# Expert tiles of two and of one granule of 128 rows in turn, placed by one-hot products

**Trace summary.** How to read it: one execution, slowest core, us unless ns; L and a number is a source line. 1 busy time by engine, 2 the same in 40 slices (tenths; PEclk the granted TensorE clock), 3 DMA queues, 4 the chain that set the end, 5 groups by cost and what they waited for, 6 DMA issues and landing times.

```text
span 4069.5 us, 59584 instructions; the slowest of 8 cores (4061.6 to 4069.5 us)
## 1 busy us (share of the span) xinstructions
PE 3839.5 (94%) x23284; PEld 2340.7 (58%) x23284; DVE 1868.4 (46%) x2283; ACT 1611.6 (40%) x1943; POOL 459.1 (11%) x349
## 2 busy tenths in 40 slices
PE   5789999999989999999869999999999999999998
PEld 3434443544435443444456777778777787778775
DVE  1333233442334333442235666556655656556554
ACT  2234222432234222441224545555454545555453
POOL 0010000020002000030030000000000222222221
PEclk8799999999999999999879999999999999999999
DMA  6312332452313332222347555566555665665553
GB/s 202 114 52 104 114 111 76 89 129 98 118 49 109 121 107 93 77 100 95 122 43 215 201 193 199 191 217 207 205 198 205 211 207 197 207 227 198 202 191 114
DMA packets 98183, 601.10 MB, mean 148 GB/s; under 512 B 17633, under 2 KB 18801, under 8 KB 31346
## 3 DMA queue, kind: packets, MB, share of 16 engines
q1 hardware_dynamic: 57376, 386.46, 28.3%
q0 software_dynamic: 38944, 209.78, 15.6%
q10 hardware_dynamic: 1586, 1.06, 0.1%
HBM read 587.78 MB, written 24.15 MB: 150 GB/s over the span
## 4 chain that ended last, share of the span: by engine, by line
PE 89%; issue 3%; DVE 3%; ACT 2%; DMA 2%; SPq 0%; DVEq 0%; ACTq 0%; POOL 0%; POOLq 0%
PE pb L837 22%; PE pb L838 21%; PE pb L839 21%; PE pb L1054 5%; PE pb L1058 5%; PE pb L1053 5%; PE pb L1008 1%; PE pb L891 1%; ACT RING L1730 1%; PE pb L805 1%; PE pb L780 1%; PE pb L889 1%; DMA STG<-ewt 1%; PE pb L980 1%; PE pb L896 1%
## 5 line engine op out<-in xcount | busy, mean ns | idle before, releaser
L837 PE MATMUL pb<-HN,RING 128*128 128x256 bf16 (+1 forms) x4864 | 1438.8, 296 | 33.7 <-DVE GT L1530 20.3
L838 PE MATMUL pb<-HN,RING 128*128 128x256 bf16 (+1 forms) x4864 | 1438.8, 296 | 7.3 <-issue 7.3
L839 PE MATMUL pb<-HN,RING 128*128 128x256 bf16 (+1 forms) x4864 | 1438.9, 296 | 0.0
L1309 DVE TENSOR_TENSOR RING<-STG,RING 128x2048 bf16<-128x2048 f32 x324 | 754.4, 2329 | 852.4 <-ACT RING L1730 851.0
L1730 ACT CAST RING<-STG 128x2048 bf16<-128x2048 f32 x324 | 614.3, 1896 | 878.0 <-PE pb L839 601.5
L837 PEld LDWEIGHTS pb<-HN,RING 128*128 128x128 bf16 x4864 | 478.8, 98 | 206.4 <-issue 44.4
L839 PEld LDWEIGHTS pb<-HN,RING 128*128 128x128 bf16 x4864 | 477.0, 98 | 174.2 <-issue 9.9
L838 PEld LDWEIGHTS pb<-HN,RING 128*128 128x128 bf16 x4864 | 476.9, 98 | 162.7 <-issue 2.3
L1309 DVE TENSOR_TENSOR RING<-HTM,RING 128x2048 bf16<-128x2048 f32 x180 | 411.4, 2292 | 321.2 <-ACT RING L1730 321.2
L837 PE MATMUL pb<-RING,MID 128*128 128x512 bf16 x1040 | 400.0, 385 | 10.3 <-DVE MID L1353 10.3
L838 PE MATMUL pb<-RING,MID 128*128 128x512 bf16 x1040 | 399.2, 384 | 0.0
(11 more groups left out here) (214 smaller groups left out, 2980.5 us busy)
## 6 DMA issues: line engine op xcount, KB each, us to landing
STG<-wall SPq DMA_DIRECT2D x144, 1024.0 KB, 5.0
HTM<-ewt SPq DMA_DIRECT2D x96, 1024.0 KB, 5.0
STG<-ewt SPq DMA_DIRECT2D x96, 1024.0 KB, 5.0
STG<-hpfm SPq DMA_DIRECT2D x8, 1024.0 KB, 7.6
Z<-h_tm POOLq DMA_DIRECT2D x16, 512.0 KB, 7.6
STG<-hfm SPq DMA_DIRECT2D x8, 1024.0 KB, 5.3
HTM<-h_tm SPq DMA_DIRECT2D x16, 512.0 KB, 9.7
yscr<-Z POOLq DMA_DIRECT2D x16, 512.0 KB, 5.5
```

Of the source, the lines that this page charges most:

```text
L837: e.matmul(out, lh, xh, start=first, stop=False)
L838: e.matmul(out, lh, xl, start=False, stop=False)
L839: return e.matmul(out, ll, xh, start=False, stop=last)
L1309: e.tensor_sub(k.W_LO[b % 4], staged(k, b), k.W_HI[b % 4]).then_inc(k.dve_wlo, 1)
```

**Timings so far.**

| what | value |
|---|---|
| time, median of 3 | 4079.24 us |
| the profiled execution's own time | 4071.09 us |
| its span, slowest core | 4069.5 us |
| TensorE busy | 3839.5 us (94%) |
| VectorE busy | 1868.4 us (46%) |
| ScalarE busy | 1611.6 us (40%) |
| GpSimd busy | 459.1 us (11%) |
| DMA | 601.10 MB, mean 148 GB/s |
| chain that ended last | TensorE 89% |

**Computes.**

```python
# x: (4, 4096, 1024) float32
a = layernorm(x + attn_block(x))        # gated causal conv + decay attention, projection, MLP
ids = argmin(dist2(rms_norm(a), centroids))          # one of 8 experts for each token
for e in range(8):                      # xn = rms_norm(a)
    h = xn @ up_w[e]                    # (1024, 4096)
    p, g = split(h, 2)
    y = (p * silu(g)) @ down_w[e]       # (2048, 1024)
    out = where(ids == e, y, out)
result = layernorm(a + (out + a))
```

**Patch.** There are still 15 tiles, but those of even number hold two granules of 128 rows and those of odd number hold one: 8 x 2 + 7 = 23 granules where there were 30. Pairs of granules of one expert go to the wide tiles; an expert's odd granule goes to a narrow tile, or to a wide one that is left. The expert of every tile is known only at run time, so all weight loads are indirect, issued by GpSimd, and begin once the places are computed. The places and the token numbers are computed on the chip by comparisons on VectorE and 16 small matmuls with one-hot matrices; the tables in DRAM and their scatters are gone. A narrow tile has the tokens as the stationary operand and 256 columns of weights as the moving one; its gated product is then transposed on TensorE before the down product.

```diff
-B = 256
-NT3 = NE + NOV
+NT3 = 15
+N2 = 8
+NGR = 23
+def nc(m):
+    return 2 - m % 2
+def cc(m):
+    return m + (m + 1) // 2
+def place(m, c):
+    return m + c if m % 2 == 0 else 2 * N2 + m // 2
...
-def pool_route_a(e, k, G, bound):
-    e.wait_ge(k.dve_rt, rt(G, 13))
...
-    e.indirect_dma_start(out=k.slot_a, out_offset=bass.IndirectOffsetOnAxis(
-        ap=k.SLA[:, G:G + 1], axis=0), in_=k.TOK[:, G:G + 1], in_offset=None,
-        bounds_check=bound, oob_is_err=False).then_inc(k.st_rta, 16)
...
     n = K_END * m + j
     wait_st3_free(e, k, n)
-    i = m - NE
+    if n == 0:
+        e.wait_ge(k.dve_ov, OV_END)
     e.indirect_dma_start(out=k.ST3[n % 4], out_offset=None, in_=k.ewt,
-                         in_offset=bass.IndirectOffsetOnAxis(ap=k.WIDX[:, i:i + 1], axis=0),
+                         in_offset=bass.IndirectOffsetOnAxis(ap=k.WIDX[:, m:m + 1], axis=0),
                          element_offset=j * 128 * 2048).then_inc(k.ld_dyn[n % 4], 16)
...
+def pe_id(e, k):
+    e.wait_ge(k.dve_ov, OV_IDP)
+    e.wait_ge(k.dve_row, 16)
+    for G in range(16):
+        mm = e.matmul(k.PB[5][:, 0:2 * NGR], k.OHR[:, G * 128:(G + 1) * 128],
+                      k.IDP[:, G * 2 * NGR:(G + 1) * 2 * NGR], start=(G == 0), stop=(G == 15))
+    mm.then_inc(k.pe_id, 1)
...
+    if nc(m) == 1:
+        out = k.PB[j % 2][:, 0:256]
         for kk in range(NCH):
+            xs = slice(kk * 128, (kk + 1) * 128)
+            sl = slice(kk * 256, (kk + 1) * 256)
+            mm = pe_three(e, out, xh[:, xs], xl[:, xs], wh[:, sl], wl[:, sl],
+                          kk == 0, kk == NCH - 1)
...
+def pe_trm(e, k, m, j):
+    n = 16 * m + j
+    e.wait_ge(k.dve_gate, n + 1)
+    if j >= 2:
+        e.wait_ge(k.dve_fmlo, n - 1)
+    e.transpose(k.PB[2 + j % 2][:, 0:128], k.GG[j % 2][:, 0:128], k.IDT).then_inc(k.pe_trm, 1)
...
     for m in range(NT3):
         for j in range(16):
             dve_wlo(e, k, NB1 + K_END * m + j + 3)
             if m and j == 0:
                 dve_z3(e, k, m - 1)
-            dve_up(e, k, m, j)
+            dve_gate(e, k, m, j)
+            if nc(m) == 2:
+                dve_fmlo(e, k, m, j)
+            elif j:
+                dve_fmlo(e, k, m, j - 1)
             if m and j == 2:
                 dve_y3(e, k, m - 1)
```

More of the change, by code:

```diff
@@ L25 @@
 EPS_L2 = 1e-8
-B = 256
-NC3 = B // 128
-NOV = (T - NE) // B
-NT3 = NE + NOV
-HUGE = 1 << 17
+NT3 = 15
+N2 = 8
+NGR = 23
+NTH = 16
 SENTINEL = 1 << 20
-LOADS_SETUP = 26
+OV_IDP, OV_IDS, OV_END = 29, 33, 43
+LOADS_SETUP = 27
 _NC_CACHE = {}
@@ L85, in rt, with of_ring @@
 def rt(G, step):
-    return 13 * G + step
+    return 12 * G + step
+def nc(m):
[4 more added lines that the diff above has]
+    return m + c if m % 2 == 0 else 2 * N2 + m // 2
+def of_ring(m):
+    return sum(nc(i) for i in range(m % 3, m, 3))
 def n_dec(t, half, c):
@@ L277, in _declare_consts @@
         cols[:, 2:10] = np.arange(8, 0, -1)
-        cols[:, 10:18] = np.arange(8)
-        cols[:, 18:18 + NOV] = B * np.arange(1, NOV + 1)
-        cols[:, 32:32 + NOV] = np.arange(NOV)
+        cols[:, 10:26] = 128 * np.arange(NTH)
+        cols[:, 26:34] = 2 * np.arange(1, 9)
+        cols[:, 34:34 + NGR] = np.arange(NGR)
+        first = np.array([place(m, 0) for m in range(NT3)])
+        cols[:, 64:64 + NT3] = first
+        cols[:, 80:80 + NT3] = first // 2
+        cols[:, 96:104] = np.arange(8)
         low = (np.arange(8)[None, :] < np.arange(8)[:, None]).astype(f32)
-        cols[:, 48:112] = low.reshape(1, 64)
+        cols[:, 128:192] = low.reshape(1, 64)
         self.COLS_I = ic("c_cols", cols)
-        self.TOK_I = ic("c_tok", (p[:, None] + 128 * np.arange(16)[None, :]).astype(np.int32))
-        self.SENT_I = ic("c_sent", np.full((max(NE, NOV) * B, 1), SENTINEL, np.int32))
+        self.IOTA_I = ic("c_iota", np.broadcast_to(p.astype(f32), (128, 128)))
+        tok = p[:, None] + 128 * np.arange(16)[None, :] + 1
+        self.TOK_I = ic("c_tok", np.concatenate([tok // 16, tok % 16], axis=1).astype(f32))
     def _declare_sbuf(self):
@@ L337, in _declare_sbuf @@
         self.TIEW = self.COLS[:, 2:10]
[L338 to L343, removed]
+        self.THR = self.COLS[:, 10:26]
+        self.TWOS = self.COLS[:, 26:34]
+        self.PLACES = self.COLS[:, 34:34 + NGR]
+        self.FIRST = self.COLS[:, 64:64 + NT3]
+        self.PAIRS = self.COLS[:, 80:80 + NT3]
+        self.IOTA8 = self.COLS[:, 96:104]
+        self.LOWER = self.COLS[:, 128:192]
+        self.IOTA = sb("IOTA", 128)
+        self.TOKA = sb("TOKA", 32)
+        sm = sb("SMALL", 896)
         off = [0]
@@ L369, in _declare_sbuf @@
         self.RT8 = small(8)
[L370 to L375, removed]
+        self.RANK, self.GRAN, self.ROW = small(16), small(16), small(16)
+        self.RT16 = small(16)
+        self.QG, self.TE, self.OE, self.PBASE, self.OBASE = (small(8), small(8), small(8),
+                                                             small(8), small(8))
+        self.TT, self.T8 = small(1), small(1)
+        self.PO, self.PM, self.DEL, self.PEND, self.EO = (small(8), small(8), small(8), small(8),
+                                                          small(8))
+        self.TKP, self.TKE, self.TKD, self.PL = small(16), small(16), small(16), small(16)
+        self.IDF, self.IDE = small(NGR), small(NGR)
+        self.EXA, self.EXB, self.EXV = small(NT3), small(NT3), small(NT3)
         self.SS4, self.MS4, self.SQ4, self.R4 = small(2), small(2), small(2), small(2)
@@ L379, in _declare_sbuf @@
         self.VE3, self.SQV3, self.RV3 = small(2), small(2), small(2)
-        assert off[0] <= 640, off[0]
+        assert off[0] <= 896, off[0]
         si = sb("SMALLI", 64, I32)
-        self.SLA, self.SLB = si[:, 0:16], si[:, 16:32]
-        self.WIDX = si[:, 32:32 + NOV]
-        self.IDS = [si[:, 48 + 2 * i:50 + 2 * i] for i in range(3)]
+        self.WIDX = si[:, 0:NT3]
+        self.IDS = si[:, 16:16 + NGR]
         M = self.MIDF
@@ L674, in pool_clear @@
         e.wait_ge(k.pe_z, 32)
-    for c in range(NC3):
+    for c in range(2):
         e.memset(k.YG[i][c], 0.0).then_inc(k.pool_clr, 1)
@@ L681, in pool_gather @@
     if m == 0:
-        e.wait_ge(k.st_rta, 256)
+        e.wait_ge(k.dve_ov, OV_IDS)
         for c in range(4):
             e.wait_ge(k.st_y[c], 64)
[L685 to L693, removed]
-    if m < 3:
-        e.wait_ge(k.pool_clr, NC3 * (m + 1))
-    for c in range(NC3):
+    if m < 3:
+        e.wait_ge(k.pool_clr, 2 * (m + 1))
+    else:
+        e.wait_ge(k.st_out[m % 3], 16 * of_ring(m))
+    for c in range(nc(m)):
+        q = place(m, c)
         e.indirect_dma_start(out=k.YG[m % 3][c], out_offset=None, in_=k.yscr,
-                             in_offset=bass.IndirectOffsetOnAxis(ap=ids[:, c:c + 1], axis=0),
+                             in_offset=bass.IndirectOffsetOnAxis(ap=k.IDS[:, q:q + 1], axis=0),
                              bounds_check=bound, oob_is_err=False).then_inc(k.ld_yg[m % 3], 16)
 def pool_out(e, k, m, bound):
-    ids = k.IDS[m % 3]
-    for c in range(NC3):
-        e.wait_ge(k.dve_y3, NC3 * m + c + 1)
+    for c in range(nc(m)):
+        q = place(m, c)
+        e.wait_ge(k.dve_y3, cc(m) + c + 1)
         e.indirect_dma_start(out=k.y_out, out_offset=bass.IndirectOffsetOnAxis(
-            ap=ids[:, c:c + 1], axis=0), in_=k.YG[m % 3][c], in_offset=None,
+            ap=k.IDS[:, q:q + 1], axis=0), in_=k.YG[m % 3][c], in_offset=None,
             bounds_check=bound, oob_is_err=False).then_inc(k.st_out[m % 3], 16)
@@ L737, in gpsimd_program @@
         pool_store_y(e, k, 3, c)
[L738 to L749, removed]
+    pool_gather(e, k, 0, last)
+    for m in range(NT3):
         for j in range(K_END):
             pool_expert(e, k, m, j)
-            if j == 12:
-                pool_out(e, k, m - 1, last_t)
+            if m == 0 and j == 5:
+                pool_clear(e, k, 1)
+                pool_clear(e, k, 2)
+            if m and j == 12:
+                pool_out(e, k, m - 1, last)
             if j == 14 and m + 1 < NT3:
-                pool_gather(e, k, m + 1, last_t)
-    pool_out(e, k, NT3 - 1, last_t)
+                pool_gather(e, k, m + 1, last)
+    pool_out(e, k, NT3 - 1, last)
     for i in range(3):
-        e.wait_ge(k.st_out[i], 16 * NC3 * ((NT3 - i + 2) // 3))
+        e.wait_ge(k.st_out[i], 16 * of_ring(NT3 + (i - NT3) % 3))
 def pe_setup(e, k):
@@ L1023, in pe_up @@
     xh, xl = k.XN_HI[m % 2], k.XN_LO[m % 2]
-    for part in range(2):
-        out = k.PB[2 * (j % 2) + part][:, 0:B]
+    wh, wl = k.W_HI[b % 4], k.W_LO[b % 4]
+    if nc(m) == 1:
+        out = k.PB[j % 2][:, 0:256]
         for kk in range(NCH):
[L1027 to L1030, removed]
-    mm.then_inc(k.pe_up, 1)
+            xs = slice(kk * 128, (kk + 1) * 128)
+            sl = slice(kk * 256, (kk + 1) * 256)
+            mm = pe_three(e, out, xh[:, xs], xl[:, xs], wh[:, sl], wl[:, sl],
+                          kk == 0, kk == NCH - 1)
+    else:
```

(199 more changed lines are left out.)

157 lines of the change are left out of this document (60 added, 97 removed).

**Effect.** Faster: a run takes 6.6% less time than it did.

The change makes the kernel faster: the ratio to the kernel before is 0.9338, with a 95% interval of 0.9311 to 0.9366. The executions compared took 3806.74 and 3814.18 us against 4077.85 and 4079.24 us. In others the cores of one die, sometimes of both, had a lower granted clock; they are left out, and where the profiled one was such a run the rows are of cores of the other die.

What follows compares the result with a forecast made beforehand. TensorE paces the expert stage; narrow tiles are bound by VectorE (75 us) with loads alike (73 us), 79 us with waits. Seven save 7 x 51 = 357 us, the start 25: 4079 - 357 - 25 = 3697 us, range 3640 to 3770.

Steps and rivals of the forecast that it cites:

- The engines' share of a narrow tile: Expert stage, narrow tile: VectorE 75 us over TensorE's 69 us, 79 us with waits between the engines included.
- VectorE's term: Narrow tile: weight split 24 x 2.29 = 55 us plus 20 us left of its other work, 75 us.
- its other work: VectorE in a narrow tile besides the split: about 22 us, 20 left, since it also finishes the wide tile before.
- The step that failed: Narrow tile's weight loads: 25.2 MB at about 345 GB/s take 73 us, about alike with the engines' work.
- The start of the stage: Expert stage's start: scatters and table reads go, first product about 10 us later, net gain 25 us.
- the 37 us load wait: First expert tile waits 37 us for a weight block issued among the scatters; most of it was to go.
- The way to the other side: Narrow tiles: eight cores can't exceed 204 GB/s, 125 us or more each, clock falls, about 4200 us; slower 0.01.

**Why the prediction was wrong in size and right in direction.**

**The main cause of the measured outcome.** The kernel is 6.6% faster because seven of fifteen expert tiles went from 130.2 to 92.1 us, 267 of the 271 us by which the mean span fell. With the new placement kept and those tiles computed at full width, they took 130 us again and cores 4 to 7 ended at 4053 to 4068 us, where those of the kernel before ended at 4062 to 4078 us. So the removal of the scatters and the new routing together gave 16 us at the most.

**Direction: right.** The forecast said that TensorE set the pace, that a narrow tile halves its columns and not its weights, and that it would become bound by the split and the loads of the weights. That is what the trace shows: 76 us of TensorE's busy time in 93 us, with casts that wait 22 us for loads.

**The engines' share of a narrow tile: the sum right, in part by luck.** It forecast 75 us of VectorE's work over 69 us of TensorE's, and 79 us with the waits between the engines. With the narrow tiles' weights not loaded at all, such a tile took 78.0 us. But in one such tile, of 78.5 us, VectorE was busy for 67 us and TensorE for 72: the order of the two was the other way round, and the waits were larger than the 4 us allowed. VectorE's term had all 24 splits, 55 us, in the tile, where 22 of them, 50 us, fell into its stretch; and its other work, given as about 22 us from 0.605 x 130 - 55, is 23.7 us by that sum and was 17 us.

**The step that failed: that the loads fit below that.** It extrapolated 204 GB/s at a DMA share of 0.59 to about 345 GB/s, hence 73 us for the 25.2 MB of a tile, and took 79 us for the whole. The rate was near: 322 to 337 GB/s were measured at a share of 0.99. What failed is the step from the rate to the time: a load can start only when a buffer is free, there are four, and the forecast priced no trip of a buffer. The tile took 92.1 us, 13 us over the forecast, in each of seven tiles: 92 of the 112 us by which 3697 us fell short of 0.9338 x 4079 = 3809 us.

How the round trip costs this, from the trace of the changed kernel (core 4, means over up blocks 6 to 15 of the narrow tiles from the fourth tile on, packets of 8 KB counted off 128 to a block): 1.5 us from the end of a split to GpSimd's issue, 1.7 us for the issue, 2.5 us to the first packet, 4.3 us to the last, 2.8 us to the cast, 1.9 us for the cast, 0.2 us to the split and 2.3 us for it. That is 17.2 us over four buffers, 4.3 us a block, where VectorE needs 2.29 + 0.28 + 0.28 = 2.85 us. This sum, from one split of a buffer to its next, is four block periods whatever the cause, so it tells where the time lies and not why; with the two waits in it at their medians, 0.8 us to the issue and 1.0 us to the cast, it is by estimate 14.7 us or 3.7 us a block, still over 2.85. In a wide tile a block lies staged for 9.9 us before it is cast, so the trip is hidden there.

Trip and not rate alone: halving the bytes of the narrow tiles' loads left them at 86.0 us with the DMA engines busy 0.51 of the time. Six buffers alone gave 86.9 us, loads by SyncE's queue alone 87.0 us, both together 79.8 us with every byte loaded, 1.8 us above the tile without loads, and 3704.70 us for the kernel. The rate is not far behind: halving the bytes did give back 6 us, both single cures held the DMA engines at a share of 0.99 for 40 us and more, and in the changed kernel the middle 35 us of a narrow tile had 0.95 at 302 GB/s. How the 14 us that loading costs divide between the rate, GpSimd's issue, its queue and the number of buffers stays open: SyncE's queue replaces both the issue and the queue.

**The start of the stage: half right.** The first product came 11 us later, as forecast (10 us), and the 37 us load wait went. But it gave back 20 us and not 35: the first tile of before had taken 148 us against 130 for the others, so only 18 us of those 37 were lost to TensorE, which was busy for 26 of them. That is 16 of the 112 us; the remaining 5 lie in the wide tiles, the last one above all.

**The way to the other side** that was named, cores that together can't exceed 204 GB/s, did not come: the narrow tile moved 255 GB/s on average with eight cores loading.

**What to carry to other kernels.**

When tiles shrink but their operands don't, price the loads by the trip of one buffer (free, issue, transfer, cast, free again) over the number of buffers, as well as by bytes over rate: here some 15 to 17 us over four against 2.85 us of engine work. The share of the DMA engines does not settle which of the two it is: 0.75 over a narrow tile was 0.95 in its middle 35 us, and the kernel before has 0.99 at 87 GB/s during its slow first load. What told here was halving the bytes, which left 8 of 14 us, and moving the same bytes with more buffers and another queue, which left 1.8. A wait in the chain costs only what the bounding engine really stood still for, which the length of the stretch beside its neighbours shows.

**What the runs showed of the hardware.**

GpSimd's issue of an indirect load takes longest when it begins while a split runs on VectorE. GpSimd's and VectorE's instructions over time in the first narrow tile of the changed kernel (start us, us, engine, line, operation):

```profile
2246.14 2.64 POOL L715 DMA_INDIRECT STG<-ewt,SMALLI  x1 [4.21 <-DVE RING L1333]
2249.04 2.44 POOL L715 DMA_INDIRECT STG<-ewt,SMALLI  x1 [0.27 <-issue]
2251.75 2.67 POOL L715 DMA_INDIRECT HTM<-ewt,SMALLI  x1 [0.27 <-issue]
```

```profile
2245.68 2.28 DVE L1333 TENSOR_TENSOR RING<-STG,RING 128x2048 bf16<-128x2048 f32 x1
...
2248.38 2.29 DVE L1333 TENSOR_TENSOR RING<-HTM,RING 128x2048 bf16<-128x2048 f32 x1
...
2251.32 2.29 DVE L1333 TENSOR_TENSOR RING<-HTM,RING 128x2048 bf16<-128x2048 f32 x1 [0.25 <-ACT RING L1852]
```

Each of the three issues ends 0.81 to 0.82 us after the split that it met (2248.78 against 2247.96, 2251.48 against 2250.67, 2254.42 against 2253.61). Over the eight cores the 724 weight issues of the expert stage that began during a split ended 0.81 us after it in the median, while the 240 during which a split began took 0.94 us, as long as those that met none. In a wide tile, where some 2.9 us lie between one split and the next, the median issue took 0.936 us; in a narrow one the groups' means were 1.54 and 1.61 us. The Trainium skill's page "SBUF — State Buffer", section "SBUF: two separate sides", says that VectorE and GpSimd share a pair of ports under an exclusive lock, for a VectorE operation with two inputs in SBUF only against a GpSimd operation that reads SBUF; whichever starts first has the pair for its whole instruction and the other waits. It also says that a load issued from SyncE's queue runs at full speed beside VectorE's operation. The first part agrees with these end times, the split having two inputs in SBUF and the issue its row numbers there. For the second, loads by SyncE's queue took 5 us off a narrow tile, but that edit changed the queue too, so no run here shows it by itself.

TensorE's granted clock, 1.00 in a wide tile, was 0.93 in the narrow one, where the engine stood still for 17 of 93 us between its products: part of them ran at 1.2 and not at 2.4 GHz, and a product of 256 columns took 293 ns in the mean against 273. With six buffers and SyncE's queue, TensorE busy 72 of 80 us, it was 0.96.
